# Four graph layers on one core: the order of VectorE's work, the gathers' indices and the store buffers in the last tiles of the three SAGE passes

## The chip, the cores and the metric

The kernel runs on one core of one Trainium2 chip. The metric is the device time of one execution in microseconds (us); lower is better.

## The reference, cut to what matters

Node rows `x` (12500 x 64), 212500 directed edges sorted by destination (`src`, `dst`), and four graph layers, each added to `x`. The change touches only the last one, three SAGE layers after a layer norm and a relu:

```python
h = jnp.maximum(_layernorm(x, axis=-1), 0.0)
def _sage_layer(h, src, dst, deg, w_self, w_neigh, b):
    h_neigh = segment_sum(h[src], dst) / deg[:, None]
    return relu(h @ w_self + h_neigh @ w_neigh + b)
h = _sage_layer(h, ..., ws0, wn0, b0)     # 64 -> 128
h = _sage_layer(h, ..., ws1, wn1, b1)     # 128 -> 128
h = _sage_layer(h, ..., ws2, wn2, b2)     # 128 -> 64
x = x + h
```

## The kernel before, in words

**A pass.** Edges are cut into tiles of 128 in order of destination. For every tile GpSimd (POOL) gathers 128 rows of a table in HBM by an indirect DMA (`pool_gathers_rows`, line 271), into one of 16 slots of `arena`; VectorE (DVE) builds a 0/1 matrix S that says which destination each edge has (line 335); TensorE multiplies the two into PSUM (line 1646 and its like; the trace names line 1377, the helper `mm`, for every matmul); VectorE adds the 128 columns so made to a window of `agg`, whose columns are nodes (lines 344 and 1147). There are three such passes for the SAGE layers, PL3a, PL3b and PL3c. In each, 1536 tiles go through loops, two of every 66 tiles being loaded row by row by SP and ScalarE instead, and then come the last 77 tiles (`LATE` 1536 to `GATHERS` 1613).

**The late stage.** Since edges are sorted, the columns of `agg` are complete from left to right, so the dense work on the nodes is laid between the last tiles. The 14 blocks of 7 x 128 nodes are taken in turns k = 0 to 13 (`late_slots`, line 206): at turn k every engine first does its share of the tiles up to `slot_at(k)`, which is 0, 8, 12, 20, 24, 32, ... 72, 77 tiles past `LATE`, so eight and four tiles alternately (five in the last), and then the body of its turn. A few turns more (the argument `more`) finish what is behind. The stage of PL3a has the bodies `slot_e`, that of PL3b `slot_f`, that of PL3c `slot_g`. In the text below they are stages E, F and G. In E, for block n:

- TensorE, turn n: the product M(n) of `agg` and `wn0` into bank 0, as soon as all adds up to that turn are in (`all_added`, line 1652) and as soon as VectorE has read M(n-1) out of bank 0 (`dve.mean<`, line 1670).
- VectorE, turn n+1, after its adds of that turn: `mean` (line 1331, M times one over the degree) and `sum` (line 1335, plus the part kept in `big`).
- ScalarE, turn n+2: `z`, the relu of the sum, into `zr_f`. It waits until TensorE has transposed z(n-1) and until SP has stored it, because there is one buffer.
- TensorE, turn n+2: ZT(n), seven transposes of z (line 1678). ScalarE, turn n+3: `zT`, their copy to SBUF. TensorE, turn n+3: the product SELF(n) (line 1674). VectorE, turn n+3: `self` (line 1342), the product plus a bias into `big`.
- SP, turn n+3: the store of z into the table of the next pass, and a wait until it has landed (`store`, line 671).

F is the same with two differences: the product BOTH(n) yields the rows to store (`tab`, ScalarE, turn n+4, one buffer) and the `self` part (line 1348), which VectorE takes in turn n+4, before the mean of its turn, and only after `tab`. G has only seven transposes of `agg` (line 1700) in turn n, and in VectorE's turn n+1 mean, sum and x (lines 1357, 1359, 1360), whose result SP writes out.

POOL gathers by indices from `idxw`, which holds 16 columns. SP fills its halves of eight from the full array `src_idx` by small DMAs (line 299), each when the eight tiles before have been summed (`next_idx_summed`, line 307); in the late stage these stand in SP's queue in one order with the stores and their waits. Between two passes POOL waits until every block of the new table is stored (lines 780, 783), the other engines at a barrier after the stage.

The order of the work is written out by hand. `Stage.after(eng, i, "who.step")` is a wait until `who` has done `step` of block i, with `<` of block i-1; `chain` is an instruction of VectorE followed by a wait for its own end.

Of the kernel before, what the change touches and what calls it, by code (L numbers as in the profile page):

```python
# [81 lines left out]
def gnn(nc, x_in, src_in, dst_in, next_in, dstrow_in, prevrow_in, ea_in, ef_in, pack_in, out):  # L82
    ctx = ExitStack()
    with ctx:
# [56 lines left out]
        def n3(ap):  # L141
            return ap.rearrange("p (c f) -> p c f", c=C7)
# [73 lines left out]

        def turn_of(k, late):

            return k - late if 0 <= k - late < NLOOP else None
# [43 lines left out]
        def pool_gathers_rows(pool, ps):  # L263

            def four(i, g, js):
                pool.wait_ge(ps.used, i * U + 4 * g + 4)
                if g % 2 == 0:
                    pool.wait_ge(ps.idx_ready[g // 2], i * 16 + 16)
                hold(pool)
                for j in js:  # L270
                    pool.indirect_dma_start(  # L271
                        out=ps.msg[:, j, :], out_offset=None, in_=table[ps.k],
                        in_offset=bass.IndirectOffsetOnAxis(ap=idxw[:, j:j + 1], axis=0)
                    ).then_inc(gathered[j], 16)

            with pool.Fori(0, FULL) as i:
                for g in range(4):
                    four(i, g, range(4 * g, 4 * g + 4))
            for g in range(-(-TAIL // 4)):
                four(FULL, g, range(4 * g, min(4 * g + 4, TAIL)))  # L280
# [187 lines left out]
        E2 = Stage("e2", pe="ZT", act="z", sp="stored", on=dict(pe=DT, act=DY))  # L468
# [4 lines left out]
        F4 = Stage("f4", act="tab", dve="self", sp="stored", on=dict(dve=E3))  # L473
# [11 lines left out]
        z_f, zs_f, zr_f, zT3 = (h_nm[:, k * NC:(k + 1) * NC] for k in range(4))  # L485
        late_tb, late_v_f = n3(h_nm[:, 4 * NC:4 * NC + NF]), h_nm[:, 0:NF]
        zr = zr_f.rearrange("p (c f) -> p c f", c=C7)
# [4 lines left out]
        def ncol(i):  # L492
            return bass.ds(i * NC, NC)
# [22 lines left out]

        s_tab = {lp: sem(f"rows_stored{n}") for n, lp in enumerate((AX1, BT, CU, DY, E2, F4))}

# [4 lines left out]
        def _(sp):  # L523
# [135 lines left out]
            def late_idx(ps, then=None):  # L659

                def tiles(frm, to):
                    for t in range(frm, to):
                        if t % HALF == HALF - 1 and t < FULL * U:
                            next_idx_summed(sp, ps, t // U, t % U // HALF)
                    if to == GATHERS and then:
                        sp.wait_ge(ps.summed, GATHERS + U)
                        first_idx(then)

                return tiles
# [7 lines left out]
            def slot_e(k):  # L677
                n = turn_of(k, 3)
                if n is not None:
                    store(E2, "act.z", n, zr_f, table_nm[4], NC)  # L680

            def slot_f(k):
                n = turn_of(k, 5)
                if n is not None:
                    store(F4, "act.tab", n, late_tb, table_nm[5], NF)

            def slot_g(k):
                n = turn_of(k, 2)
                if n is not None:
                    GX.after(sp, n, "dve.x")  # L690
                    sp.dma_start(out[:, n * NF:(n + 1) * NF], x_nm[:, n * NF:(n + 1) * NF]).then_inc(out_stored, 16)
# [5 lines left out]
            late_slots("sp", (), sp, slot_f, late_idx(PL3b, PL3c), 5)  # L697
            barrier(sp, "sp")
            idx_pass(PL3c)
            late_slots("sp", (), sp, slot_g, late_idx(PL3c), 2)  # L700
# [5 lines left out]
        def _(pool):  # L706
# [73 lines left out]
            pool.wait_ge(s_tab[E2], 16 * NLOOP)  # L780
            pool_gathers_rows(pool, PL3b)
            arrive(pool, "pool")
            pool.wait_ge(s_tab[F4], 16 * NLOOP)
# [5 lines left out]
        def _(act):  # L789
# [187 lines left out]

            def slot_f(k):
                if (n := turn_of(k, 3)) is not None:
                    F2.after(act, n, "pe.ZT")  # L980
                    copy(F3, n, "zT", zT3, bank(2, NC), "pe.BOTH<")
                if (n := turn_of(k, 4)) is not None:
                    F3.after(act, n, "pe.BOTH")
                    copy(F4, n, "tab", late_tb, n3(bank(4, NC))[:, :, 0:D], "sp.stored<")
                if (n := turn_of(k, 2)) is not None:
                    F1.after(act, n, "dve.sum")
                    copy(F2, n, "z", zr_f, zs_f, "pe.ZT<", func=ACT.Relu)
                if (n := turn_of(k, 1)) is not None:
                    cleared(F1, n)
# [8 lines left out]
        def _(dve):  # L998
# [365 lines left out]
            late_slots("dve", (E1, E3), dve, slot_e, late_adds(PL3a), 3)  # L1364
# [5 lines left out]
            late_slots("dve", (GX,), dve, slot_g, late_adds(PL3c), 1)  # L1370
# [4 lines left out]
        def _(pe):  # L1375
# [291 lines left out]
            def slot_e(k):  # L1667
# [7 lines left out]
                if (n := turn_of(k, 2)) is not None:  # L1675
                    E2.after(pe, n, "act.z")
                    E3.after(pe, n, "act.zT<")
                    E2.done(transposes(2, lambda c: zr[:, c, :], P, H), "pe", "ZT")

            def slot_f(k):  # L1680
# [8 lines left out]
                if (n := turn_of(k, 2)) is not None:  # L1689
                    F2.after(pe, n, "act.z")  # L1690
                    F3.after(pe, n, "act.zT<")
                    F2.done(transposes(2, lambda c: zr[:, c, :], P, H), "pe", "ZT")
# [84 lines left out]
```

## Time and profile before

| | us |
|---|---|
| median of 3 runs (lowest, highest) | 13048.93 (13046.14, 13051.72) |
| the profiled execution, its own time | 13047.52 |
| its span, from first to last instruction | 13045.4 |
| granted TensorE clock, mean over the span | 0.521 |

An instruction's line in the trace's order of time reads: start, duration, engine, line, operation, what it writes and reads, number of instructions merged, and in brackets the engine's idle time before it and what ended that. PE is TensorE, and an fp32 matmul shows as two records. PEclk is the clock granted to TensorE as a share of 2.4 GHz: 0.50 is 1.2 GHz.

### The profile page before, as it was taken

How to read it: one execution, taken by the hardware profiler on the slowest of the kernel's cores; microseconds unless marked ns; L12 is line 12 of the kernel's file. 1: busy time of each engine (PE TensorE's matmuls, PEld its weight loads, DVE VectorE, ACT ScalarE, POOL GpSimd, SP SyncE). 2: the span in 40 equal slices, each digit the busy share in tenths (PEclk: the TensorE clock that was granted, in tenths of full speed). 3: DMA queues.
4: the chain of work that ended last, by engine and by line, in shares of the span. 5: the costliest groups of instructions: out<-in, count | busy, mean ns of one | idle time of the engine just before them, and what ended most of it. 6: DMA issues, size and time to landing. Idle time of an engine off the chain costs nothing. (4 is left out here: it accounts for less than half of the span.)

```text
span 13045.4 us, 264879 instructions
## 1 busy us (share of the span) xinstructions
PE 8745.5 (67%) x35955; PEld 5925.6 (45%) x35955; DVE 6473.0 (50%) x21931; ACT 1250.2 (10%) x2364; POOL 9476.2 (73%) x10009
## 2 busy tenths in 40 slices
PE   6888888777777767777765555556666665555555
PEld 5666666555555545555552222234444444222222
DVE  4444443555555666666664444444444444444444
ACT  1000001333333310000010000000000001000000
POOL 5777775677777677777757777776777775777777
PEclk5555555555555555555555555556555556555555
DMA  4333332444444211111111111111222221111111
GB/s 101 86 85 86 86 85 69 98 105 105 105 105 105 66 38 40 39 40 39 40 32 29 29 29 29 29 31 58 56 56 56 56 56 45 29 29 29 29 29 37
DMA packets 950090, 749.86 MB, mean 57 GB/s; under 512 B 649608, under 2 KB 664810, under 8 KB 948699
## 3 DMA queue, kind: packets, MB, share of 16 engines
q0 software_dynamic: 314592, 375.63, 12.7%
q1 hardware_dynamic: 615632, 361.48, 10.2%
q14 instruction: 1105, 9.05, 0.2%
q10 hardware_dynamic: 18732, 3.22, 0.1%
q8 instruction: 29, 0.48, 0.0%
HBM read 649.93 MB, written 84.39 MB: 56 GB/s over the span
## 5 line engine op out<-in xcount | busy, mean ns | idle before, releaser
L1377 PE MATMUL PS<-arena 128*64 128x128 f32 (+2 forms) x23278 | 6050.6, 432 | 3691.4 <-DVE agg L344 1816.9
L1377 PEld LDWEIGHTS PS<-arena 128*64 128x64 f32 (+2 forms) x23278 | 3654.6, 223 | 5859.8 <-issue 2930.0
L292 POOL DMA_INDIRECT arena<-table,idxw x4992 | 4737.5, 949 | 1631.9 <-issue 1427.5
L271 POOL DMA_INDIRECT arena<-table,idxw x4839 | 4574.6, 945 | 1642.4 <-issue 1352.3
L344 DVE TENSOR_TENSOR agg<-PS,agg 64x128 f32 (+2 forms) x9600 | 2738.6, 285 | 4785.0 <-PE PS L1377 4350.8
L335 DVE TENSOR_SCALAR arena<-PS,rel 128x128 f32<-128x128 f32 x7976 | 2594.8, 338 | 14.9 <-issue 14.2
L1377 PE MATMUL PS<-W,arena 17*128 17x64 f32 (+4 forms) x4308 | 887.9, 404 | 30.7 <-DMA arena<-ef_in 14.4
L1377 PEld LDWEIGHTS PS<-W,arena 17*128 17x128 f32 (+3 forms) x4308 | 841.4, 310 | 127.1 <-issue 118.2
L1293 DVE TENSOR_TENSOR_SCAN arena<-arena,PS 64x512 f32<-64x512 bf16 x416 | 528.9, 1271 | 580.3 <-PE PS L1558 576.9
L1377 PE MATMUL PS<-big 128*128 128x64 f32 x3328 | 767.9, 412 | 15.4 <-DMA big<-dst_term 12.0
L1377 PEld LDWEIGHTS PS<-big 128*128 128x128 f32 x3328 | 740.9, 327 | 64.6 <-issue 56.0
L1558 PE MATMUL PS<-W,arena 128*64 128x128 f32 x1664 | 517.5, 413 | 248.5 <-DMA arena<-table,idxw 246.1
L1558 PEld LDWEIGHTS PS<-W,arena 128*64 128x64 f32 x1664 | 202.8, 146 | 577.9 <-issue 563.0
L1222 DVE TENSOR_TENSOR arena<-arena 128x256 f32<-128x256 f32 x416 | 181.5, 436 | 513.2 <-DMA arena<-table,idxw 488.3
L792 ACT ACTIVATE agg<-W 128x896 f32<-128x896 f32 x28 | 26.3, 940 | 3855.1 <-PE PS L1377 3855.1
L335 DVE TENSOR_SCALAR arena<-W,rel_end 128x128 f32<-128x128 f32 x1672 | 365.3, 297 | 0.2 <-DVE arena L1282 0.2
L924 ACT ACTIVATE arena<-PS 128x256 f32<-128x256 f32 x416 | 159.8, 384 | 1940.3 <-PE PS L1565 1940.3
L818 ACT ACTIVATE arena<-PS 128x512 f32<-128x512 f32 x208 | 124.2, 597 | 1979.5 <-PE PS L1377 1949.1
L869 ACT ACTIVATE arena<-arena 128x256 f32<-128x256 f32 x416 | 173.2, 416 | 1387.8 <-DVE arena L1222 1383.8
L860 ACT ACTIVATE big<-big,W 128x512 f32<-128x512 bf16 x416 | 293.4, 705 | 7.0 <-DMA big<-relative 6.9
L1565 PE MATMUL PS<-W,arena 64*128 64x64 f32 x1664 | 282.3, 322 | 2.0
L863 ACT ACTIVATE big<-big 128x512 f32<-128x512 f32 x416 | 261.9, 630 | 13.1
(124 smaller groups left out, 2159.3 us busy)
## 6 DMA issues: line engine op xcount, KB each, us to landing
arena<-table,idxw POOLq DMA_INDIRECT x9831
arena<-table SPq DMA_DIRECT2D x6144, 0.2 KB
arena<-table ACTq DMA_DIRECT2D x6144, 0.2 KB
arena<-ea_in SPq DMA_DIRECT2D x208, 256.0 KB
edge_term<-arena SPq DMA_DIRECT2D x208, 256.0 KB
big<-relative SPq DMA_DIRECT2D x208, 256.0 KB
big<-dst_term SPq DMA_DIRECT2D x1664, 32.0 KB
arena<-edge_term SPq DMA_DIRECT2D x208, 256.0 KB
```

Source lines behind the costliest of these rows:

```text
L271: pool.indirect_dma_start(out=ps.msg[:, j, :], out_offset=None, in_=table[ps.k], in_offset=bass.IndirectOffsetOnAxis(ap=idxw[:, j:j + 1], ...
L292: pool.indirect_dma_start(out=ps.msg[:, j, :], out_offset=None, in_=table[ps.k], in_offset=bass.IndirectOffsetOnAxis(ap=idxw[:, j:j + 1], ...
L335: dve.tensor_scalar(out=S[:, j % U, :], in0=numbers, scalar1=column[:, bass.ds(i * U + ps.first + j, 1)], scalar2=None, op0=ALU.is_equal). ...
L344: dve.tensor_tensor(out=win, in0=acc_slot(j, ps.rows), in1=win, op=ALU.add).then_inc(ps.added, 1)
L860: act.activation(gap, rel_all[:, g // 2, g % 2 * 4 * P:(g % 2 + 1) * 4 * P], ACT.Square, bias=neg_col).then_inc(spread, 1)
L863: act.activation(ST[:, g % 2 * 4:g % 2 * 4 + 4, :], gap.rearrange("p (t e) -> p t e", t=4), ACT.Relu, bias=1.0, scale=-1.0).then_inc(sprea ...
L869: act.activation(msg1[:, 4 * g:4 * g + 4, 0:D], pre[:, g % 2, :].rearrange("p (t f) -> p t f", t=4), ACT.Relu).then_inc(relued, 1)
L1222: dve.tensor_tensor(pre[:, g % 2, :], pre[:, g % 2, :], msg_f[:, 4 * g * D:4 * (g + 1) * D], ALU.add).then_inc(PL1.used, 1)
L1293: dve.tensor_tensor_scan(out=run[:, g % 2, :], data0=mask[:, g // 2, (g % 2) * 4 * P:(g % 2 + 1) * 4 * P], data1=bank(g % 2, 4 * P, rows=D ...
L1377: return pe.matmul(out_, lhsT, rhs, start=start, stop=stop)
L1558: pe.transpose(bank(g % 2, P, j % 4 * P, D), PL2.msg[:, j, :], w("ident")).then_inc(PL2.used, 1)
L1565: last = pe.transpose(bank(4 + g % 2, D, j * D), run[:, g % 2, j * P:(j + 1) * P], w("ident")[0:D, 0:D])
```

## The change

- VectorE takes `mean` and `sum` (in G mean, sum and x) of block k in turn k instead of k+1; `self` of E goes from turn n+3 to n+4, and ahead of the mean.
- ScalarE takes `z` in turn n+1 instead of n+2. In F `tab` is taken ahead of `zT`. In the turns behind the last tile `z` goes first.
- `zr_f` and `late_tb_f` are two buffers each; a `z` or `tab` waits for the store of the block before last. SP issues a store and goes on without waiting for it. Two semaphores per stage (even and odd blocks) count the stores.
- SP no longer loads indices in the late stage. POOL takes the last 77 gathers' indices straight from `src_idx`, in straight-line code (before, 64 of them were in the loop and 13 in straight-line code).
- SP loads the next pass's first 16 columns of `idxw` when the 1536 looped tiles are summed, instead of at the end of the late stage.

```diff
+        def all_stored(eng, stage):
+            for h in range(2):
+                eng.wait_ge(late_stored[stage][h], NLOOP // 2 * 16)
...
-            with pool.Fori(0, FULL) as i:
+            with pool.Fori(0, LATE // U) as i:
                 for g in range(4):
                     four(i, g, range(4 * g, 4 * g + 4))
-            for g in range(-(-TAIL // 4)):
-                four(FULL, g, range(4 * g, min(4 * g + 4, TAIL)))
+            late_gathers(pool, ps, ps.used, LATE, GATHERS)
+
+        def late_gathers(pool, ps, used, frm, to):
+            for t in range(frm, to):
+                if t % 4 == 0:
+                    pool.wait_ge(used, t + 4)
+                    hold(pool)
+                pool.indirect_dma_start(
+                    out=ps.msg[:, t % U, :], out_offset=None, in_=table[ps.k],
+                    in_offset=bass.IndirectOffsetOnAxis(ap=src_idx[:, ps.first + t:ps.first + t + 1], axis=0)
+                ).then_inc(gathered[t % U], 16)
...
-        z_f, zs_f, zr_f, zT3 = (h_nm[:, k * NC:(k + 1) * NC] for k in range(4))
-        late_tb, late_v_f = n3(h_nm[:, 4 * NC:4 * NC + NF]), h_nm[:, 0:NF]
+        z_f, zs_f, zT3, *zr_f = (h_nm[:, k * NC:(k + 1) * NC] for k in range(5))
+        late_tb_f = [h_nm[:, 5 * NC + k * NF:5 * NC + (k + 1) * NF] for k in range(2)]
...
-            def late_idx(ps, then=None):
...
+            def late_idx(ps, then):
+                for h in range(2):
+                    sp.wait_ge(ps.idx_ready[h], LATE // U * 16 + 16)
+                sp.wait_ge(ps.summed, LATE + U)
+                first_idx(then)
 
             def store(stage, what, n, src, dst, width):
                 stage.after(sp, n, what)
-                sp.dma_start(dst[:, n * width:(n + 1) * width], src).then_inc(s_tab[stage], 16)
-                sp.wait_ge(s_tab[stage], n * 16 + 16)
-                sp.sem_inc(stage.sem["sp"], 1)
+                sp.dma_start(dst[:, n * width:(n + 1) * width], src).then_inc(late_stored[stage][n % 2], 16)
...
-            late_slots("sp", (), sp, slot_e, late_idx(PL3a, PL3b), 3)
+            late_idx(PL3a, PL3b)
+            for n in range(NLOOP):
+                store(E2, "act.z", n, zr_f[n % 2], table_nm[4], NC)
+            all_stored(sp, E2)
...
+            def features_e(n):
+                E1.after(act, n, "dve.sum")
+                if n > 1:
+                    E2.after(act, n - 1, "pe.ZT<")
+                    act.wait_ge(late_stored[E2][n % 2], 16 * (n // 2))
+                copy(E2, n, "z", zr_f[n % 2], zs_f, func=ACT.Relu)
+
             def slot_e(k):
+                if k >= NLOOP and (n := turn_of(k, 1)) is not None:
+                    features_e(n)
                 if (n := turn_of(k, 3)) is not None:
                     E2.after(act, n, "pe.ZT")
                     copy(E3, n, "zT", zT3, bank(2, NC), "pe.SELF<")
-                if (n := turn_of(k, 2)) is not None:
-                    E1.after(act, n, "dve.sum")
-                    copy(E2, n, "z", zr_f, zs_f, "pe.ZT<", "sp.stored<", func=ACT.Relu)
+                if k < NLOOP and (n := turn_of(k, 1)) is not None:
+                    features_e(n)
                 if (n := turn_of(k, 1)) is not None:
                     cleared(E1, n)
...
             def slot_f(k):
+                if k >= NLOOP and (n := turn_of(k, 1)) is not None:
+                    features_f(n)
+                if (n := turn_of(k, 4)) is not None:
+                    F3.after(act, n, "pe.BOTH")
+                    if n > 1:
+                        act.wait_ge(late_stored[F4][n % 2], 16 * (n // 2))
+                    copy(F4, n, "tab", n3(late_tb_f[n % 2]), n3(bank(4, NC))[:, :, 0:D])
                 if (n := turn_of(k, 3)) is not None:
                     F2.after(act, n, "pe.ZT")
                     copy(F3, n, "zT", zT3, bank(2, NC), "pe.BOTH<")
...
             def slot_e(k):
-                if (n := turn_of(k, 1)) is not None:
-                    mean_and_self(E1, E2, n)
-                if (n := turn_of(k, 3)) is not None:
+                if (n := turn_of(k, 4)) is not None:
                     E3.after(dve, n, "pe.SELF")
                     chain(E3, n, "self", dve.tensor_tensor(
                         n3(big[:, ncol(n)]), n3(bank(4, NC)), bcast("sb1", H), ALU.add))
+                if (n := turn_of(k, 0)) is not None:
+                    mean_and_self(E1, E2, n)
 
             def slot_f(k):
...
-                if (n := turn_of(k, 1)) is not None:
+                if (n := turn_of(k, 0)) is not None:
                     mean_and_self(F1, F2, n)
 
             def slot_g(k):
-                if (n := turn_of(k, 1)) is not None:
+                if (n := turn_of(k, 0)) is not None:
...
-            late_slots("dve", (E1, E3), dve, slot_e, late_adds(PL3a), 3)
+            late_slots("dve", (E1, E3), dve, slot_e, late_adds(PL3a), 4)
...
-                    E2.done(transposes(2, lambda c: zr[:, c, :], P, H), "pe", "ZT")
+                    E2.done(transposes(2, lambda c: zr[n % 2][:, c, :], P, H), "pe", "ZT")
```

## Rows read from the trace of the kernel before

**Rows 1.** The page: busy time of each engine over the span, share, instructions.

```profile
PE 8745.5 (67%) x35955; PEld 5925.6 (45%) x35955; DVE 6473.0 (50%) x21931; ACT 1250.2 (10%) x2364; POOL 9476.2 (73%) x10009
```

**Rows 2.** Windows: looped PL3c, stages E, F, G; length, busy per engine, PEclk, DMA, GB/s.

```profile
12500.00:12600.00 100.00, 53.87 (x167) 24.30 (x168) 43.91 (x165) 0.00 (x0) 75.60 (x81) 0.50 0.14 29
8753.00:8920.00 167.00, 116.15 (x638) 106.94 (x639) 78.99 (x188) 37.53 (x42) 73.56 (x75) 0.74 0.17 54
10841.00:11019.00 178.00, 107.17 (x644) 103.23 (x644) 75.44 (x193) 43.47 (x56) 74.06 (x75) 0.78 0.15 47
12941.00:13045.00 104.00, 53.93 (x252) 39.52 (x252) 60.27 (x188) 0.00 (x0) 70.81 (x74) 0.50 0.20 55
```

**Rows 3.** Gathers, line 271: 10840 to 11025 us; what ended idle, 8740 to 8925.

```profile
L271 POOL DMA_INDIRECT arena<-table,idxw x80: 938/944/1802, 10840.2 to 11024.1; - x80
...
  DMA idxw<-src_idx: 30.9, 3
```

**Rows 4.** Order of time, stage E, TensorE: M after four tiles, then after eight.

```profile
8822.96 1.82 PE L1377 MATMUL PS<-W,agg 64*128 64x128 f32 x14 [3.12 <-DVE h_nm L1331]
8824.71 3.33 PE L1377 MATMUL PS<-W,h_nm 128*128 128x128 f32 x14
8827.83 1.10 PE L1383 MATMUL PS<-W,h_nm 128*128 128x128 f32 x7
8828.87 1.96 PE L1377 MATMUL PS<-arena 128*64 128x128 f32 x16
8835.00 3.35 PE L1377 MATMUL PS<-W,agg 64*128 64x128 f32 x14 [4.17 <-DVE h_nm L1331]
8838.28 3.35 PE L1377 MATMUL PS<-W,h_nm 128*128 128x128 f32 x14
```

**Rows 5.** Order of time, stage E, VectorE: the first of four adds, the mean.

```profile
8819.98 0.28 DVE L1147 TENSOR_TENSOR agg<-PS,agg 64x128 f32 x1 [0.73 <-PE PS L1377]
...
8821.83 1.08 DVE L1331 TENSOR_TENSOR h_nm<-PS,rdeg 128x896 f32<-128x896 f32 x1
```

**Rows 6.** Who waited for the mean, line 1331 (us, times): stage E, then F.

```profile
  PE PS L1377: 47.0, 13
...
  PE PS L1377: 58.3, 13
```

**Rows 7.** Order of time, stage F: self and M(8), then M(10), each with BOTH.

```profile
10930.46 0.62 DVE L1348 TENSOR_TENSOR big<-PS,W 128x448 f32<-128x448 f32 x1 [1.85 <-ACT h_nm L792]
10932.27 3.36 PE L1377 MATMUL PS<-W,agg 128*128 128x128 f32 x14 [5.85 <-DVE h_nm L1331]
10935.42 2.78 PE L1377 MATMUL PS<-W,h_nm 128*128 128x128 f32 x14
...
10957.38 2.73 PE L1377 MATMUL PS<-W,agg 128*128 128x128 f32 x14 [3.81 <-DVE h_nm L1331]
10959.90 2.50 PE L1377 MATMUL PS<-W,h_nm 128*128 128x128 f32 x14
```

**Rows 8.** Order of time, end of stage E: M(13), z(13), SELF(12), first gather of PL3b.

```profile
8904.88 1.82 PE L1377 MATMUL PS<-W,agg 64*128 64x128 f32 x14 [3.18 <-DVE h_nm L1331]
...
8915.32 0.94 ACT L792 ACTIVATE h_nm<-h_nm 128x896 f32<-128x896 f32 x1
8915.47 1.83 PE L1377 MATMUL PS<-W,h_nm 128*128 128x128 f32 x14 [1.01 <-ACT h_nm L792]
...
8919.75 0.94 POOL L271 DMA_INDIRECT arena<-table,idxw  x1 [33.44 <-DMA table<-h_nm]
```

**Rows 9.** Order of time, end of stage F: M(13), first gather of PL3c.

```profile
10994.03 3.36 PE L1377 MATMUL PS<-W,agg 128*128 128x128 f32 x14 [5.89 <-DVE h_nm L1331]
...
11019.14 0.94 POOL L271 DMA_INDIRECT arena<-table,idxw  x1 [45.77 <-DMA table<-h_nm]
```

**Rows 10.** Order of time, end of stage G: block 13's transposes, last instruction of VectorE.

```profile
13039.65 0.97 PE L1700 MATMUL PS<-W,agg 64*128 64x64 f32 x7 [2.56 <-DVE h_nm L1357]
...
13042.17 0.62 DVE L1360 SCALAR_TENSOR_TENSOR x_nm<-h_nm,x_nm 128x448 f32<-128x448 f32 x1
```

More of the change, by code:

```diff
@@ L467, in gnn @@
         E1 = Stage("e1", pe="M", dve="mean sum", act="zero", on=dict(pe=D1, dve=D1, act=D0))
-        E2 = Stage("e2", pe="ZT", act="z", sp="stored", on=dict(pe=DT, act=DY))
+        E2 = Stage("e2", pe="ZT", act="z", on=dict(pe=DT, act=DY))
         E3 = Stage("e3", pe="SELF", act="zT", dve="self", on=dict(pe=CT, act=CT, dve=CU))
@@ L472, in gnn @@
         F3 = Stage("f3", pe="BOTH", act="zT", on=dict(pe=E3, act=E3))
-        F4 = Stage("f4", act="tab", dve="self", sp="stored", on=dict(dve=E3))
+        F4 = Stage("f4", act="tab", dve="self", on=dict(dve=E3))
         GX = Stage("gx", pe="T", dve="mean sum x")
@@ L484, in gnn @@
         aggc, kept = uT, zT[:, 0:NF]
-        z_f, zs_f, zr_f, zT3 = (h_nm[:, k * NC:(k + 1) * NC] for k in range(4))
-        late_tb, late_v_f = n3(h_nm[:, 4 * NC:4 * NC + NF]), h_nm[:, 0:NF]
-        zr = zr_f.rearrange("p (c f) -> p c f", c=C7)
+        z_f, zs_f, zT3, *zr_f = (h_nm[:, k * NC:(k + 1) * NC] for k in range(5))
+        late_tb_f = [h_nm[:, 5 * NC + k * NF:5 * NC + (k + 1) * NF] for k in range(2)]
+        late_v_f = h_nm[:, 0:NF]
+        zr = [n3(a) for a in zr_f]
         def nf(i):
@@ L515, in chunk @@
             return slice(c * n, (c + 1) * n)
-        s_tab = {lp: sem(f"rows_stored{n}") for n, lp in enumerate((AX1, BT, CU, DY, E2, F4))}
+        s_tab = {lp: sem(f"rows_stored{n}") for n, lp in enumerate((AX1, BT, CU, DY))}
+        late_stored = {lp: [sem(f"late_stored{n}_{h}") for h in range(2)] for n, lp in enumerate((E2, F4))}
         block = ctx.enter_context(nc.Block())
@@ L657, in idx_pass @@
                 row_numbers_done(sp, ps, "sp")
-            def late_idx(ps, then=None):
[L661 to L669, printed above, removed]
+            def late_idx(ps, then):
[3 more added lines that the diff above has]
+                first_idx(then)
@@ L671, in store @@
             def store(stage, what, n, src, dst, width):
                 stage.after(sp, n, what)
-                sp.dma_start(dst[:, n * width:(n + 1) * width], src).then_inc(s_tab[stage], 16)
-                sp.wait_ge(s_tab[stage], n * 16 + 16)
-                sp.sem_inc(stage.sem["sp"], 1)
[L677 to L691, printed above, removed]
+                sp.dma_start(dst[:, n * width:(n + 1) * width], src).then_inc(late_stored[stage][n % 2], 16)
             idx_pass(PL3a)
-            late_slots("sp", (), sp, slot_e, late_idx(PL3a, PL3b), 3)
+            late_idx(PL3a, PL3b)
@@ L695, in _ @@
+            for n in range(NLOOP):
+                store(E2, "act.z", n, zr_f[n % 2], table_nm[4], NC)
+            all_stored(sp, E2)
             barrier(sp, "sp")
             idx_pass(PL3b)
-            late_slots("sp", (), sp, slot_f, late_idx(PL3b, PL3c), 5)
+            late_idx(PL3b, PL3c)
+            for n in range(NLOOP):
+                store(F4, "act.tab", n, late_tb_f[n % 2], table_nm[5], NF)
+            all_stored(sp, F4)
             barrier(sp, "sp")
             idx_pass(PL3c)
-            late_slots("sp", (), sp, slot_g, late_idx(PL3c), 2)
+            for n in range(NLOOP):
+                GX.after(sp, n, "dve.x")
+                sp.dma_start(out[:, n * NF:(n + 1) * NF], x_nm[:, n * NF:(n + 1) * NF]).then_inc(out_stored, 16)
@@ L779, in _ @@
             arrive(pool, "pool")
-            pool.wait_ge(s_tab[E2], 16 * NLOOP)
+            all_stored(pool, E2)
             pool_gathers_rows(pool, PL3b)
             arrive(pool, "pool")
-            pool.wait_ge(s_tab[F4], 16 * NLOOP)
+            all_stored(pool, F4)
             pool_gathers_rows(pool, PL3c)
@@ L976, in _, with features_f @@
             row_pass(PL3b)
-            def slot_f(k):
+            def features_f(n):
+                F1.after(act, n, "dve.sum")
+                if n > 1:
+                    F2.after(act, n - 1, "pe.ZT<")
+                copy(F2, n, "z", zr_f[n % 2], zs_f, func=ACT.Relu)
+            def slot_f(k):
+                if k >= NLOOP and (n := turn_of(k, 1)) is not None:
+                    features_f(n)
+                if (n := turn_of(k, 4)) is not None:
+                    F3.after(act, n, "pe.BOTH")
+                    if n > 1:
+                        act.wait_ge(late_stored[F4][n % 2], 16 * (n // 2))
+                    copy(F4, n, "tab", n3(late_tb_f[n % 2]), n3(bank(4, NC))[:, :, 0:D])
                 if (n := turn_of(k, 3)) is not None:
@@ L981, in slot_f @@
                     copy(F3, n, "zT", zT3, bank(2, NC), "pe.BOTH<")
[L982 to L987, printed above, removed]
+                if k < NLOOP and (n := turn_of(k, 1)) is not None:
+                    features_f(n)
                 if (n := turn_of(k, 1)) is not None:
@@ L1369, in _ @@
             row_sums_pass(PL3c)
-            late_slots("dve", (GX,), dve, slot_g, late_adds(PL3c), 1)
+            late_slots("dve", (GX,), dve, slot_g, late_adds(PL3c), 0)
             barrier(dve, "dve")
@@ L1691, in slot_f @@
                     F3.after(pe, n, "act.zT<")
-                    F2.done(transposes(2, lambda c: zr[:, c, :], P, H), "pe", "ZT")
+                    F2.done(transposes(2, lambda c: zr[n % 2][:, c, :], P, H), "pe", "ZT")
             def slot_g(k):
```

## The prediction, made before the change was built

> **What bounds the kernel now.** First the page: POOL is the busiest engine, 73% of the span [rows 1]. Then the windows by stage, since that share is an average. In a looped stretch of PL3c POOL is busy 75.60 of 100 us with 81 gathers, TensorE 54 [rows 2]; a gather takes 944 ns in the median [rows 3] and the next starts about 0.3 us after it, 100 / 81 = 1.24 us for each, back to back. Such a stretch is bound by POOL. Stage G still goes at that pace (74 gathers in 104 us), but E and F do not: 75 gathers would take 94 us, and the stages last 167 and 178 [rows 2]. There POOL waits, 30.9 us of it in stage E for indices [rows 3], and that costs nothing: it is ahead of TensorE, whose sums of a late tile start straight after the transposes (1.10 us at 8827.83, sums from 8828.87) [rows 4].
>
> What sets a turn of E and F is a circle of two engines. TensorE: M, SELF, transposes, sums of the tiles (8822.96 to 8830.83 [rows 4]). VectorE, for four tiles: four adds, each with an S matrix behind it, 8819.98 to 8821.83, 1.85 us, then the mean of the *previous* block, 1.08 us [rows 5], and only then TensorE starts M at 8822.96. TensorE is idle 3.12 us there, 4.17 us in the turn of eight tiles [rows 4]. The mean stands in the circle although its input was ready a turn ago. All 26 such waits are counted: 47.0 us in E, 58.3 us in F [rows 6]. F waits longer because VectorE has `self` ahead of its mean, and that has to wait for ScalarE's `tab`, which has to wait for the store: 1.85 us idle, then 0.62 for self, and TensorE idle 5.85 [rows 7].
>
> **The change, part by part.** All sums are of us in the profiled execution.
>
> *Means.* With the mean in its own turn, VectorE's order is adds(k), self, mean(k), and TensorE can start M(k) when the adds end. The idle left before M is what it was in E less the mean: 4.17 - 1.08 = 3.1 for eight tiles, 3.12 - 1.08 = 2.0 for four [rows 4, 5]. Per stage six turns of eight, six of four, and the last of five tiles at 2.1: 18.6 + 12.0 + 2.1 = 32.7. E goes from 47.0 to 32.7, **14.3**. F has the same tiles and the same adds, and its self and tab leave the circle, so it goes from 58.3 to 32.7 [rows 6], **25.6**. What hides the work that moved: self (1.1 in E, 0.62 in F) runs while TensorE does M (at least 1.82), and mean and sum (2.2) while it does the second product (at least 1.8), the transposes and the first four sums (1.10 and half of 1.96) [rows 4]. If that cover were gone, the adds would start late (rival D).
>
> *Clock.* The first product after an idle of 3.12 takes 1.82 us and the next 3.33; after 4.17 both take 3.35 [rows 4]. PEclk in the stages is 0.74 and 0.78 [rows 2], a mixture of 1.2 and 2.4 GHz. From first start to last end a pair takes 6.6 after the long idle, 5.1 after the short one [rows 4], 3.6 where both go at 2.4 GHz (twice the 1.83 seen after an idle of 1.01 [rows 8]). After the change the eight-tile turns have the idle that four-tile turns have today: five pairs in E save 1.5, **7.5**. In F a pair takes 5.9 after 5.85 and 5.0 after 3.81 [rows 7]; six turns at the long idle save 0.8, **4.8**. For the four-tile turns, idle 2.0, no row exists. Bounds: 5.1 as after 3.12, and 3.6 as after 1.01. 2.0 lies in the middle and so do I: 0.75 each for six pairs in E, 0.7 for five in F, **8.0**. Together 20.3, with ends at 0 (after a shorter idle no row shows a slower pair) and 45 (all pairs at 3.6).
> The Trainium skill (TensorE: Matmul & The Clock Gate, Part 1) says that the half-rate clock is the default state and that activity releases it; by that the whole clock term should be got, and more as the stage fills up, which is rival A.
>
> *Buffers and stores.* z(n) no longer waits for the store of n-1, and SP no longer waits behind each store. In E's turns this was beside the circle, so nothing is added; in F it is what made tab late, counted above.
>
> *End of E.* POOL starts PL3b 14.87 after M(13) starts [rows 8], behind mean(13) in turn 14, z(13) in turn 15 and its store. Afterwards mean and sum follow M(13) at once, and z waits for the transposes of that turn: M, SELF, ZT end at +6.0 (the same three run from 8822.96 to 8828.93 [rows 4]), and from z to the gather it is 4.4 as today (8915.32 to 8919.75), 10.5 with the start: 4.3 earlier. But TensorE has three more rounds SELF, ZT, about 3.6 each, and reaches the next pass some 2 later than today. POOL can run 16 tiles (20 us) ahead and then needs new indices, which SP loads when eight tiles are summed; by my count (eight sums and a load of some 2 us behind that late start) that is about 1.5 late. **2.8**, bounds 0 and 4.3.
>
> *End of F.* 25.1 from M(13) to POOL's first gather of PL3c [rows 9]. The chain is M, BOTH(10), ZT, then three rounds; a round was product, zT, tab, self (4.8 us) and is now product, transposes, zT (about 4.1), less a z(13) that is put in ahead. **1.6**, bounds 0 and 3.
>
> *G.* A turn of six tiles costs POOL 7.4 and the circle less (six adds, transposes 0.97, three VectorE operations of 0.62), so POOL binds and the mean's place gains nothing, but at the end the chain behind the last gather loses a group: today block 12's three operations precede T(13) at 13039.65, and VectorE ends at 13042.79 [rows 10]. With them gone, and T(12) earlier, **2.0**, bounds 0.6 and 2.4.
>
> *Indices.* 64 gathers per pass leave the loop; their indices come from `src_idx`. A gather is the same instruction on another address; the last 13 were in straight-line code already and stand in the row with a median of 944 ns, so 0. Bounds: 0 and +0.86 per gather, the longest gather there (1.80 us) less 0.94 [rows 3]. SP's 8 to 9 index loads and POOL's waits go, and those were hidden. The next pass's first indices come earlier, and POOL waits there for the table, so nothing.
>
> Sum: 14.3 + 25.6 + 20.3 + 2.8 + 1.6 + 2.0 = **66.6**. The profiled execution took 13047.5, 1.4 below the median of 13048.9, so 12981 against its own time and **12982** in terms of the median.
>
> **Rivals.**
> A. *Full clock.* The stage fills up and every pair goes at 3.6: 45 instead of 20.3 for the clock, 91 in all, **12958**. For: the pairs after 1.01 idle. Against: some products after 3.1 idle are at half clock, and each eight-tile turn still has 3.1. Gathers would allow it: 77 x 1.25 = 96 per stage against about 115.
> C. *Only the waits.* The clock stays as mixed as now: 66.6 - 20.3 = 46.3, **13003**.
> D. *VectorE late for its adds.* Mean and sum now stand between two turns' adds. If the product's result came so late that adds(k+1) start 2.2 later in all 26 turns, 57 of the 66.6 are given back: **13039**, within 0.2%. It decides when TensorE's way from the end of M to its fourth sum is under 2.2; at full clock it is still 3.8 (1.8 + 0.9 + 1.1), which speaks against.
> S. *Slower.* The gathers with indices from the wide array cost more. In G each +x counts fully, 77x; in E and F from the point at which 77 x (1.25 + x) exceeds the shortened 125 and 118 us (x = 0.37 and 0.28). At the bound of 0.86: 66 + 38 + 45 = 149 lost against 66.6 gained, **13131**. It turns slower than before at x = 0.51. Against: nothing in the trace makes a gather depend on where its indices lie.
> No rival is needed for an edit that doesn't act: the 26 waits are named in the trace, and the edit takes out what they wait for.
>
> **How the numbers follow.** Forecast 0.45, A 0.2, C 0.23, D 0.07, S 0.05. 0.2% is 26 us, about what a measurement can tell from no change. Faster holds the first three, 0.88; same is D, 0.07; slower is S, 0.05. The range reaches from just beyond A to just beyond C with the ends' bounds off: 46.3 - 2.8 - 1.6 - 1.4 = 40, about 13009; low 12953. S and most of D stay out.
>
> **What would show it.** TensorE before M waits for an add (line 1147's successor) and not for the mean, with 32 to 34 us in each stage; in windows the stages are 125 to 140 us long and PEclk over 0.8; gathers stay at 944 ns; block 12's x no longer stands between the last add and T(13). A long wait of VectorE for TensorE ahead of adds, or a gather over 1 us as median, would make the prediction wrong, by D or by S.

## The result and the profile after

| | before | changed |
|---|---|---|
| median of the runs (lowest, highest), us | 13048.2 (13046.1, 13051.7) | 12950.9 (12948.9, 12959.6) |
| span of the profiled execution | 13045.4 | 12947.1 |
| ratio, 95% interval | | 0.9926 [0.9909, 0.9944] |

The change takes 97 us; 67 were forecast, and 12951 lies 2 us below the range. Where they came from can be read off the trace by cutting the span at five instants: M(0) and M(13) of stages E and F, and POOL's first gather of the pass behind each.

| stretch, us | before | changed | gain | forecast |
|---|---|---|---|---|
| start to M(0) of E | 8753.5 | 8755.9 | -2.4 | 0 |
| E, M(0) to M(13) | 151.4 | 113.3 | 38.1 | 14.3 + 12.0 = 26.3 |
| M(13) to POOL's first gather of PL3b | 14.9 | 8.9 | 6.0 | 2.8 |
| PL3b up to M(0) of F | 1922.1 | 1922.6 | -0.5 | 0 |
| F, M(0) to M(13) | 152.2 | 102.0 | 50.2 | 25.6 + 8.3 = 33.9 |
| M(13) to POOL's first gather of PL3c | 25.1 | 20.7 | 4.4 | 1.6 |
| PL3c with stage G, to the end | 2026.3 | 2023.7 | 2.6 | 2.0 |

The page of the changed kernel shows next to nothing of this: POOL is still at 73%, for the change lies in 2% of the span.

```profile
PE 8703.5 (67%) x35955; PEld 5867.0 (45%) x35955; DVE 6471.9 (50%) x21931; ACT 1249.7 (10%) x2364; POOL 9481.5 (73%) x10009
```

The windows from M(0) to M(13), E and F, first of the kernel before (length, busy of PE, PEld, DVE, ACT, POOL, PEclk, DMA, GB/s):

```profile
8753.48:8904.88 151.40, 104.05 (x553) 95.63 (x553) 72.33 (x181) 30.48 (x34) 72.83 (x74) 0.73 0.16 50
10841.83:10994.03 152.20, 92.37 (x554) 89.33 (x554) 68.64 (x182) 36.36 (x46) 73.54 (x74) 0.77 0.16 48
```

and of the changed one:

```profile
8755.89:8869.19 113.30, 87.94 (x553) 77.82 (x554) 72.79 (x182) 32.07 (x37) 74.11 (x74) 0.80 0.24 75
10800.68:10902.69 102.01, 75.56 (x553) 69.22 (x554) 69.21 (x182) 37.64 (x47) 74.05 (x74) 0.93 0.24 71
```

TensorE has the same number of matmuls in these stretches. Its idle time (length less busy) falls from 47.4 to 25.4 us in E and from 59.8 to 26.5 in F, 55 in all. Its busy time falls from 104.0 to 87.9 and from 92.4 to 75.6, 33 in all. The matmuls are the same, so this part is the clock: PEclk goes from 0.73 to 0.80 and from 0.77 to 0.93.

What became of the idle time before M [rows 6] is in the list of who waited for whom. TensorE's waits in stage E of the changed kernel (us in total, times, longest):

```profile
PE PS L1396 <- DVE big L1359: 16.4, 9, 2.6
PE PS L1396 <- DMA arena<-table,src_idx: 4.7, 4, 1.7
PE PS L1396 <- DVE agg L1166: 4.0, 3, 2.3
```

and in stage F:

```profile
PE PS L1396 <- DMA arena<-table,src_idx: 14.2, 21, 1.6
PE PS L1396 <- DVE big L1367: 8.8, 7, 1.6
PE PS L1396 <- DVE agg L1166: 3.4, 2, 2.3
```

I had looked for M to wait for an add (now line 1166) with 32 to 34 us in each stage. It waits 4.0 and 3.4. Two turns in order of time, TensorE in E, against [rows 4], show why:

```profile
8806.45 1.33 PE L1396 MATMUL PS<-arena 128*64 128x128 f32 x8
8807.72 1.83 PE L1396 MATMUL PS<-W,agg 64*128 64x128 f32 x14
8810.99 1.80 PE L1396 MATMUL PS<-W,h_nm 128*128 128x128 f32 x14 [1.45 <-DVE big L1359]
8812.63 0.93 PE L1402 MATMUL PS<-W,h_nm 128*128 128x128 f32 x7
8813.49 1.96 PE L1396 MATMUL PS<-arena 128*64 128x128 f32 x16
```

and VectorE beside it (adds of this turn, self, mean, sum):

```profile
8807.92 0.28 DVE L1166 TENSOR_TENSOR agg<-PS,agg 64x128 f32 x1 [3.22 <-PE PS L1396]
...
8809.77 1.08 DVE L1359 TENSOR_TENSOR big<-PS,W 128x896 f32<-128x896 f32 x1
8810.88 1.09 DVE L1350 TENSOR_TENSOR h_nm<-PS,rdeg 128x896 f32<-128x896 f32 x1
8812.01 1.09 DVE L1354 TENSOR_TENSOR h_nm<-h_nm,big 128x896 f32<-128x896 f32 x1
```

M starts at 8807.72, right behind the sums of its tiles and *before* the first add of its turn at 8807.92. TensorE now waits at SELF instead, for VectorE's self, which stands behind the adds.

The reason is in the code. I had described `all_added` as a wait for all adds up to that turn, and that is false: it waits only for the adds that reach the columns of block n. It waits for `tiles_before(n, ROW_TILES)` adds, that is 7n - 14 tiles past `LATE`: -14, -7, 0, 7, 14, 21, 28, ... The turns do more than that, `slot_at`: 0, 8, 12, 20, 24, 32, 36, ... So M(k) needs no add of its own turn up to k = 8; after that it needs one at k = 9, none at 10, then 3, 2 and 5. Before, it waited for the mean of block k-1; that mean stood behind *all* adds of turn k, and so held M behind them too. The mean cost TensorE itself and the adds ahead of it.

### The profile page after: what moved, and what is told of

The parts are those of the page before. It is cut to its first block and busy times, and to the rows that moved or that the text cites. A ratio compares the mean times of both kernels' runs of the same rounds, so it can differ in the third digit from the quotient of the medians.

```text
span 12947.1 us, 264726 instructions
## 1 busy us (share of the span) xinstructions
PE 8703.5 (67%) x35955; PEld 5867.0 (45%) x35955; DVE 6471.9 (50%) x21931; ACT 1249.7 (10%) x2364; POOL 9481.5 (73%) x10009
## 3 DMA queue, kind: packets, MB, share of 16 engines
q10 hardware_dynamic: 18732, 3.22, 0.1%
## 5 line engine op out<-in xcount | busy, mean ns | idle before, releaser
L307 POOL DMA_INDIRECT arena<-table,idxw x4992 | 4741.2, 950 | 1631.8 <-issue 1428.6
L276 POOL DMA_INDIRECT arena<-table,idxw x4608 | 4347.7, 944 | 1472.1 <-issue 1324.8
L794 ACT ACTIVATE h_nm<-h_nm 128x896 f32<-128x896 f32 x28 | 26.4, 943 | 3876.4 <-DVE h_nm L1354 3869.7
L292 POOL DMA_INDIRECT arena<-table,src_idx x231 | 228.5, 989 | 70.4 <-issue 66.7
```

Source lines behind the costliest of these rows:

```text
L276: pool.indirect_dma_start(out=ps.msg[:, j, :], out_offset=None, in_=table[ps.k], in_offset=bass.IndirectOffsetOnAxis(ap=idxw[:, j:j + 1], ...
L292: pool.indirect_dma_start(out=ps.msg[:, t % U, :], out_offset=None, in_=table[ps.k], in_offset=bass.IndirectOffsetOnAxis(ap=src_idx[:, ps. ...
L307: pool.indirect_dma_start(out=ps.msg[:, j, :], out_offset=None, in_=table[ps.k], in_offset=bass.IndirectOffsetOnAxis(ap=idxw[:, j:j + 1], ...
```

## The experiments

My theory from here on: (1) the mean was the only thing that held M behind its turn's adds; (2) a good part of the gain is TensorE's clock, which the waits had kept low; (3) self has taken the mean's place in the circle of a turn; (4) the buffers are needed for the new order, the index part is not. The rival to (1): M waits for its turn's adds anyway and the excess over the forecast is clock and stage ends. The nine kernels ran in three groups, each beside the kernel before on the same chip; the chips differ by up to 26 us (the kernel before: 13068.6, 13042.6 and 13052.9). So differences are taken to the kernel before of the same group, or between stages in the traces. "Below the kernel before" means this; the changed kernel is 97.6 below by changed_again, which stands in another group than m_waits_all, self_first and idxw_gathers.

The traces must not be compared by their spans alone. The stretch ahead of M(0) of E, which the edits leave as it is, takes from 8745 to 8766 us in them, and the profiled executions of m_waits_all, self_first and idx_only are 18 to 23 us shorter than the medians of these kernels.

| kernel | us | before, same chip | ratio, interval | E | F |
|---|---|---|---|---|---|
| m_waits_all | 13006.2 | 13068.6 | 0.9952 [0.9936, 0.9969] | 131.8 | 117.9 |
| self_first | 12966.6 | 13068.6 | 0.9924 [0.9907, 0.9940] | 106.7 | 101.4 |
| idx_only | 13061.5 | 13068.6 | 0.9995 [0.9986, 1.0005] | 150.4 | 146.3 |
| idxw_gathers | 12968.3 | 13068.6 | 0.9923 [0.9907, 0.9940] | 113.9 | 102.8 |
| changed_again | 12944.9 | 13042.6 | 0.9924 [0.9907, 0.9940] | 112.7 | 101.2 |
| one_buffer | 13016.1 | 13042.6 | 0.9979 [0.9970, 0.9989] | 143.5 | 127.8 |
| m_waits_filled | 12948.9 | 13042.6 | 0.9926 [0.9910, 0.9943] | 111.7 | 106.7 |
| less_skew | 12934.3 | 13042.6 | 0.9917 [0.9900, 0.9933] | 104.8 | 102.4 |
| z_last | 12956.3 | 13052.9 | 0.9923 [0.9907, 0.9940] | 113.1 | 103.0 |

E and F are the us from M(0) to M(13) in the trace.

### m_waits_all: the kernel I had predicted

```diff
-                pe.wait_ge(ps.added, tiles_before(n, ROW_TILES) + 4)
+                pe.wait_ge(ps.added, slot_at(n) + 4)
```

(in E, F and G alike, since all three call `all_added`)

> The changed kernel, but TensorE's product M(k) (in the last pass the transposes) waits until all adds up to slot_at(k) are in, where the changed kernel waits only for the tiles that reach block k (tiles_before, 14 tiles fewer in the first turns and 2 fewer in turn 12). Theory 1 (the mean was the only thing that held M behind the adds of its own turn, and M never needed most of those adds): the idle before M comes back, 3.1 us in turns of eight tiles and 2.0 in turns of four, about 33 us in each of the stages E and F where the changed kernel has 4.0 and 3.4, the waits of SELF and BOTH for VectorE's self (16.4 and 8.8) go, and some of the clock is lost: 12970 to 12990 us. This is what my prediction took the changed kernel to be (12982). Theory 2 (M waits for all adds of its turn anyway, and the excess gain over my prediction is clock and ends of stages): no effect, within 3 us of the changed kernel's 12951.

62.4 us faster than the kernel before, where the changed kernel is 97.6 faster: 35 of the 97 are given back by this one wait, and the traces say the same (18.5 in E, 15.9 in F). 62 stands beside the 67 that I had forecast. TensorE's waits in E of this kernel:

```profile
PE PS L1396 <- DVE agg L1166: 33.1, 13, 3.8
PE PS L1396 <- DMA arena<-table,src_idx: 1.4, 1, 1.4
```

and in F:

```profile
PE PS L1396 <- DVE agg L1166: 35.9, 13, 3.9
PE PS L1396 <- DMA arena<-table,src_idx: 1.5, 2, 0.8
```

My arithmetic had given 32.7 for each, and it was right to within 3 us for a kernel whose M waits for all adds. Theory (1) holds and its rival falls. By median the run came out 16 us above the upper end of the range I gave here, but that was worked out from a chip on which the kernel before took 20 us less. The difference of 62.4 lies within the 58 to 78 that the range stands for.

### m_waits_filled: what the clock is worth at the same waits

```diff
+            def filler():
+                hold(pe)
+                for c in range(C7):
+                    mm(bank(0, H, c * H), w("ident"), w("ws1"))
+
             def slot_e(k):
                 if (n := turn_of(k, 0)) is not None:
+                    E1.after(pe, n, "dve.mean<")
+                    if n > 0:
+                        filler()
                     all_added(PL3a, n)
-                    E1.after(pe, n, "dve.mean<")
```

(on top of m_waits_all, and the same in F; the products land in bank 0, which M then overwrites)

> The kernel m_waits_all (M behind all adds of its turn) with seven extra products per turn that write bank 0 before M overwrites it, put where TensorE is idle: 26 times 7 products of 128x128, 1.8 us each time at 2.4 GHz and 3.35 at 1.2. Their result is not used. If the clock is what makes pairs of products 5 to 6.6 us long instead of 3.6, and an idle TensorE is what lowers it, filling 2 of the 2.0 to 3.1 us of idle makes all pairs short: E from 131.8 to 112-120, F from 117.9 to 105-112, 15 to 30 us below m_waits_all's ratio of 0.9952. If the clock has no part in the time of the stages: no faster than m_waits_all, or up to 20 us slower where the extra products reach past the adds.

With 182 products more, the kernel is *faster* than m_waits_all by 31 us (93.7 against 62.4 below the kernel before). The windows of E and F are these (m_waits_all has PEclk 0.74 and 0.86 in its own):

```profile
8751.67:8863.36 111.69, 98.83 (x736) 90.00 (x736) 73.04 (x182) 32.20 (x37) 72.94 (x74) 0.92 0.26 76
10794.65:10901.35 106.70, 90.48 (x736) 87.50 (x736) 69.30 (x182) 37.68 (x47) 74.42 (x74) 0.96 0.25 69
```

PEclk rises to 0.92 and 0.96, and a turn of eight tiles, with its filler (the third line), goes at 2.4 GHz throughout:

```profile
8791.30 0.93 PE L1402 MATMUL PS<-W,h_nm 128*128 128x128 f32 x7
8792.16 1.96 PE L1396 MATMUL PS<-arena 128*64 128x128 f32 x16
8794.05 1.83 PE L1396 MATMUL PS<-W 128*128 128x128 f32 x14
8797.19 1.80 PE L1396 MATMUL PS<-W,agg 64*128 64x128 f32 x14 [1.32 <-DVE agg L1166]
8798.92 1.83 PE L1396 MATMUL PS<-W,h_nm 128*128 128x128 f32 x14
```

So (2) holds: with M still behind all adds, the clock is worth 20 us in E (131.8 to 111.7) and 11 in F (117.9 to 106.7). The Trainium skill (TensorE: Matmul & The Clock Gate, Part 1) says that the reduced clock is the state without activity and that activity lifts it; this run agrees, 0.74 to 0.92 with useless products alone.

m_waits_all also has what no row of before had, pairs of products after an idle of 2.0 us:

```profile
8793.10 1.80 PE L1396 MATMUL PS<-W,agg 64*128 64x128 f32 x14 [2.02 <-DVE agg L1166]
8794.83 1.83 PE L1396 MATMUL PS<-W,h_nm 128*128 128x128 f32 x14
...
8812.97 3.32 PE L1396 MATMUL PS<-W,agg 64*128 64x128 f32 x14 [2.02 <-DVE agg L1166]
8816.22 3.35 PE L1396 MATMUL PS<-W,h_nm 128*128 128x128 f32 x14
```

3.6 us one time, 6.6 the other, after the same idle. So the idle just before a pair does not fix its clock, though I had taken 3.6 to 5.1 for such pairs from that idle alone. The trace of the kernel before could have told me. I had read one pair there after 3.12 us of idle, 1.82 and 3.33 [rows 4]; two turns earlier stands one after 3.11 us with both products at 1.2 GHz:

```profile
8797.85 3.35 PE L1377 MATMUL PS<-W,agg 64*128 64x128 f32 x14 [3.11 <-DVE h_nm L1331]
8801.13 3.32 PE L1377 MATMUL PS<-W,h_nm 128*128 128x128 f32 x14
```

### self_first: what holds the turn now

```diff
             for k in range(NLOOP + more):
+                if ahead:
+                    ahead(k)
                 if k < NLOOP:
                     tiles(at, slot_at(k))
```

(`ahead` is, for VectorE in E and F, the step self of block k-4, taken out of the body)

> The changed kernel, but VectorE does self of block k-4 at the start of turn k, ahead of the adds of that turn, in E and F. Theory 1 (in the changed kernel the circle of a turn runs over self, which stands behind the adds where the mean stood before, and SELF and BOTH wait for it 16.4 and 8.8 us): these waits vanish, E shortens from 113 us by 10 to 16, F from 102 by 0 to 5 because TensorE waits there for gathers too (14.2 us; 77 gathers take 96 us): 12930 to 12941. Theory 2 (those waits only stand in for the time the adds need anyway): the adds start 1.1 us later, the waits move to M or the sums, and the time is within 4 us of 12951.

By its ratio it can't be told from the changed kernel (102.0 below the kernel before against 97.6), and the gain that I had expected in the time (12930 to 12941, 107 or more below the kernel before) did not come. The stages show the effect: E takes 106.7 against 113.3 and 112.7 in two traces of the changed kernel, F 101.4 against 102.0 and 101.2. TensorE's waits in E:

```profile
PE PS L1402 <- DMA arena<-table,src_idx: 11.9, 12, 2.2
PE PS L1402 <- DVE agg L1168: 5.0, 3, 2.4
```

The 16.4 for self are gone, and 7 of them came back as waits for gathers, so E shortens by 6 to 7 where I expected 10 to 16. In F the 8.8 for self are gone too, but PEclk there is 0.85 where two traces of the changed kernel have 0.93 and 0.95, and the stage is no shorter. So (3) holds as far as the waits go, and it was worth less than the waits. The next bound is seen: 77 gathers at 1.25 us are 96 us, and both stages are within 11 of it. POOL has nothing left to wait for; between its gathers in F of this kernel it stands idle 0.3 us each time:

```profile
POOL arena L294 <- issue: 22.2, 73, 0.3
POOL arena L294 <- PE PS L1402: 0.3, 1, 0.3
```

### one_buffer: the part I had given no price

```diff
-                if n > 1:
-                    E2.after(act, n - 1, "pe.ZT<")
-                    act.wait_ge(late_stored[E2][n % 2], 16 * (n // 2))
+                if n > 0:
+                    E2.after(act, n, "pe.ZT<")
+                    act.wait_ge(late_stored[E2][(n - 1) % 2], 16 * ((n + 1) // 2))
```

(the same for `tab` and for z in F, and both names of each pair on one buffer; behind the last tile z comes after zT, as in z_last below)

> The changed kernel with one buffer each for the relu output z and for tab (a write waits for the transposes and the store of the block before; in the turns behind the last tile z comes after zT, since the other order would lock). Theory 1 (the two buffers are needed by the new order: z(k-1) must then wait for TensorE's transposes at the end of turn k and for a store of 2.5 us, VectorE's sum(k) waits for z(k-1), and the adds of turn k+1 stand behind that sum): the adds start 2 to 5 us late in most turns, 30 to 90 us slower than the changed kernel, so that little or nothing of the gain is left. Theory 2 (the buffers are beside the circle, as I had it in the prediction for the turns): within 5 us of the changed kernel.

71 us slower than the changed kernel, 26 faster than the kernel before. Who waits for whom in E:

```profile
ACT h_nm L794 <- PE PS L1398: 104.5, 11, 12.6
DVE h_nm L1350 <- ACT h_nm L794: 46.4, 11, 5.0
PE PS L1392 <- DVE big L1355: 28.2, 8, 4.9
```

VectorE's sum (here line 1350) waits for z of the block before, which waits for the transposes at the end of TensorE's turn (line 1398); the adds stand behind the sum, self behind the adds, and TensorE waits for self. E and F are 31 and 27 us longer than in changed_again, and their ends 7 each. So the new order needs the second buffers. "Beside the circle, so nothing is added" can be true of the old order alone. What two buffers do there no run shows, nor how the 71 us are shared between z's buffer and tab's.

### idx_only and idxw_gathers: the index part alone, and everything else without it

```diff
-            with pool.Fori(0, FULL) as i:
+            with pool.Fori(0, LATE // U) as i:
...
+            late_gathers(pool, ps, ps.used, LATE, GATHERS)
```

(on the kernel before; SP's index loads leave the late stage with it, its orders and buffers stay)

> The kernel before with one part of the change: the last 77 gathers of each pass take their indices from src_idx in straight-line code, SP loads no indices in the late stage, the next pass's first ones are loaded early. Orders and buffers as before. If POOL's 30 us of waits for indices in each of E and F are hidden, as predicted: within 5 us of the kernel before (13048), the median gather stays at 944 ns, and M's waits for the mean stay at 47 and 58 us. In F up to 5 us may go because SP has less in its queue ahead of the stores. If a gather from src_idx costs more (rival S): slower by 77 times the difference in stage G alone.

0.9995 [0.9986, 1.0005], 7 us by medians. M waits for the mean 47.5 us in E, as before. F is 146.3 instead of 152.2 and M's waits there are 53.1 instead of 58.3, about the 5 us that I had allowed for a shorter queue on SP.

```profile
PE PS L1387 <- DVE h_nm L1341: 47.5, 13, 4.9
```

idxw_gathers is the reverse edit on the changed kernel, with SP's index loads put back between the stores.

> The changed kernel with the index part undone: the last 77 gathers read idxw again, 64 of them in the loop, and SP loads the indices between the stores (stores without waits, two buffers, VectorE's new order stay). Theory 1 (with stages of 113 and 102 us against 96 us of gathers POOL has little slack left, so that its waits for indices, up to 13 us at a time, are no longer hidden): slower than the changed kernel by 10 to 40 us, 12960 to 12990, with TensorE's waits for gathers up from 4.7 and 14.2 us. Theory 2 (the index part stays hidden): within 4 us of 12951.

Here I was wrong: no cost. The kernel is 100.3 below the kernel before, E takes 113.9 and F 102.8, and TensorE waits 6.2 and 14.9 for gathers against 4.7 and 14.2. POOL waits 2.9 us for indices in E, where the kernel before had 30.9 [rows 3]: the index loads now come in time. I take this to be because SP no longer waits behind each store, which is not shown by itself; my mistake was to carry over POOL's waits of 13 us from a kernel in which the loads came late. Neither way round can the index part be told from nothing. The median gather is 944 ns from `src_idx` and from `idxw`, so rival S is out.

### less_skew: one turn less between the steps

On top of self_first, for example:

```diff
-                if (n := turn_of(k, 2)) is not None:
+                if (n := turn_of(k, 1)) is not None:
                     E2.after(pe, n, "act.z")
```

(likewise zT and SELF/BOTH from 3 to 2, tab and self from 4 to 3)

> The kernel self_first with one turn less between a block's steps: transposes of z one turn after M instead of two, zT and the products SELF and BOTH two turns after M instead of three, tab and self three instead of four. If z is ready in its own turn, nothing waits longer, one round of 3.6 us falls from the end of E and of F, and z(13) no longer stands behind the last transposes: 6 to 8 us below self_first, 10 to 14 below the changed kernel. If z comes too late for the transposes of the next turn, TensorE waits for ScalarE in each turn, and the kernel is 10 or more slower than the changed one.

12934.3 (12927.4 to 12938.2), the fastest of all: 10.7 us below the changed kernel on the same chip (12939.7 to 12947.0; no run of one reaches into the other's) and, each taken to its own kernel before, 6 below self_first. E is 104.8, and from M(13) of F to the next pass's first gather it takes 15.4 us instead of 22.3 and 20.7. TensorE still waits for gathers, 9.7 us in E and 12.9 in F:

```profile
PE PS L1402 <- DMA arena<-table,src_idx: 9.7, 9, 1.6
...
PE PS L1402 <- DMA arena<-table,src_idx: 12.9, 17, 1.2
```

### changed_again and z_last: the ends of the stages

> The changed kernel itself, on the chip of the other three of this group, as their reference. Its ratio to the kernel before was 0.9926 where it was first timed; 0.992 to 0.993 is expected, and in the trace E 113 us and F 102 us from M(0) to M(13).

E 112.7, F 101.2; the ends are 12.1 and 22.3 us, where the first trace had 8.9 and 20.7. The clock makes the difference at the end of E: in this trace M(13) takes 3.18 us, SELF(10) behind it 3.35 and the transposes 1.29, where the first trace has 1.80, 1.83 and 0.93, and z(13) stands behind them.

```profile
8857.97 3.18 PE L1396 MATMUL PS<-W,agg 64*128 64x128 f32 x14 [2.28 <-DVE agg L1166]
8861.08 3.35 PE L1396 MATMUL PS<-W,h_nm 128*128 128x128 f32 x14
8861.26 1.09 DVE L1350 TENSOR_TENSOR h_nm<-PS,rdeg 128x896 f32<-128x896 f32 x1 [2.44 <-PE PS L1396]
8864.23 1.29 PE L1402 MATMUL PS<-W,h_nm 128*128 128x128 f32 x7
```

z_last drops the special order behind the last tile (`if k >= NLOOP` goes, z always comes last):

> The changed kernel, but in the turns behind the last tile ScalarE keeps the order of the other turns, so that z(13) comes behind zT (and in F behind tab and zT). Theory 1 (it is this order that brings z(13), and with it POOL's start of the next pass, forward): in E 1 to 3 us more between M(13) and the first gather of the next pass (8.9 and 12.1 us in two traces of the changed kernel), in F, where z(13) is not what is stored last, up to 1 us less; together 0 to 3 us slower, which only the traces can tell. Theory 2 (the ends gained from the mean in its own turn): no difference, ends of 9 to 12 and 20 to 22 us.

Ends of 12.9 and 17.8 us, in all 30.7 against 29.6 and 34.4 for the changed kernel. The two traces of the changed kernel differ by more than that order could be worth, so it stays open whether it gains anything; by these traces it is a few us at most.

## Why the prediction was wrong, point by point

- **What bounds the kernel; that the 26 waits for the mean are what the change removes:** right. POOL binds the loops and G, TensorE and VectorE the stages E and F, and the stages shrank.
- **"TensorE can start M(k) when the adds end. The idle left before M is what it was in E less the mean":** this step failed. I took the adds for a dependence of M because they stood before it in time. M needed almost none of them, and its waits for adds are 4.0 and 3.4 us where I had 32.7 in each stage. With that step made true (m_waits_all) the waits are 33.1 and 35.9, and the kernel gains 62 against my 67. In the changed kernel, where it is not, the idle in E and F falls by 55 instead of 40, and the clock gains more.
- **Clock, 20.3 with ends at 0 and 45:** right in that a shorter idle gives clock back, too small: 33 (16 in E, 17 in F), since the idle that remained was shorter than I had it. The way to 20.3, a price for each pair by the idle before it, was wrong: pairs after 2.0 us go either way, and so do pairs after 3.1. In m_waits_all, for which the term was in truth worked out, TensorE's busy time falls by 6.8 in E and 12.0 in F against my 12.0 and 8.3. That 18.8 stands so near 20.3 is luck, two misses that cancel.
- **Rival A (full clock, 12958)** came nearest in time, but not as its mechanism has it: PEclk in E is 0.80. The missing piece was idle time, which no rival held.
- **What hides self:** right for a kernel with M behind the adds (no wait for self in m_waits_all). In the changed kernel M is over before self begins, and self itself is in the circle, 16.4 and 8.8 us.
- **Buffers, 0:** wrong. In E they were priced at nothing because they stood beside the old circle; in the new order, undoing both pairs costs 71.
- **End of E 2.8, end of F 1.6:** 6.0 and 4.4 in the first pair of traces, 2.8 and 2.8 by changed_again. PL3b lost 0.5, not the 1.5 that I had taken off for late indices. G 2.0 against 2.6: right. **Indices 0:** right, shown both ways.
- **Rival D (VectorE late for its adds):** not seen in the changed kernel, but it is what one_buffer does, by way of z. The sign that I named for it was a bad one: VectorE does wait for TensorE ahead of its adds, 3.22 us at 8807.92, but a VectorE that waits is early and not late.
- **The range:** its low end, 2 us above the measured time, assumed that the waits were known and only the clock was open. The kernel's own numbers, 7n - 14 against `slot_at`, would have told otherwise, without any measurement.

## What to carry to other kernels

When a wait is taken away, work out what its waiter then depends on, from the numbers in the wait instructions; what stood ahead of the old releaser in its queue may never have been a dependence, and then the gain is the releaser *and* all of its queue. An instruction in an in-order queue that another engine waits for should stand ahead of the work which that engine does not need, and the buffers that this order asks for are part of its price. Where an engine's granted clock is low in a stage in which it waits, taking the wait away can give back more than the wait itself: 31 us here for products that computed nothing.

## What the runs showed of the hardware that I had not expected

Gathers are slowed beside one kind of VectorE instruction. In stage E of the changed kernel all gathers that take over 1.1 us start while a `sum` runs (line 1354, two inputs from SBUF); this happens at seven of its thirteen instances. The earlier in the sum such a gather starts, the longer it takes: 0.07 us into it 1.84 us, 0.22 us 1.69, 0.39 us 1.51, 0.52 us 1.39, 0.75 us 1.15. All five end 1.90 to 1.91 us after the sum began, which is 0.8 us after it ended. A gather that had started before the sum takes its usual 0.94 us (at 8794.11, 0.73 us before a sum, for one).

```profile
8767.41 1.09 DVE L1354 TENSOR_TENSOR h_nm<-h_nm,big 128x896 f32<-128x896 f32 x1
8767.63 1.69 POOL L292 DMA_INDIRECT arena<-table,src_idx  x1 [0.30 <-issue]
...
8812.01 1.09 DVE L1354 TENSOR_TENSOR h_nm<-h_nm,big 128x896 f32<-128x896 f32 x1
8812.08 1.84 POOL L292 DMA_INDIRECT arena<-table,src_idx  x1 [0.30 <-issue]
```

The mean, which reads PSUM and SBUF, slows none: one that starts 0.39 us into a mean (8794.11) takes 0.94. The kernel before has the same, eight such gathers in E and six in F. The Trainium skill (GPSIMD Engine Reference, section 1, Specifications) says that GpSimd's SBUF interfaces are shared with VectorE and are contended by VectorE instructions with two SBUF inputs; the trace agrees, 1.84 us against 0.944, though no run here took the sum away to show the cause. The 1.80 us gather that I had taken as the bound for another index array is one of them; it starts 0.10 us into a sum:

```profile
10970.22 1.09 DVE L1335 TENSOR_TENSOR h_nm<-h_nm,big 128x896 f32<-128x896 f32 x1
10970.32 1.80 POOL L271 DMA_INDIRECT arena<-table,idxw  x1 [0.30 <-issue]
```

In stages bound by gathers, as E and F nearly are now, up to 0.9 us per turn (1.84 less 0.944) may no longer be hidden; this is an estimate, and no run tests it.
